# Int8 cross-attention: values rounded in one VectorE pass into 8-bit integers and turned in pairs, a second bank for chunk 0's products, six probability rows

## The edit

Values are rounded by VectorE alone: one pass per 1024 tokens multiplies by the inverse scale and writes 8-bit integers, the conversion at the output doing the rounding. GpSimd's part is gone. `vq` shrinks to 4096 bytes a partition, and pairs of bytes are turned as one bf16 element, so that a chunk has four turns instead of eight; ScalarE's copy takes bytes in and writes two token groups in bf16. All of chunk 0's odd product tiles, value tiles too, go to `spare`. The freed memory makes a sixth `prob` row. `wq` takes the place of `vq` and that row, and the output weights `wp` are loaded over the score rows, after the last unit's second piece, instead of over `vq` after the last value turn. In the order, value turn m stands two slots behind rounding m.

```diff
-    NPR = 5
+    NPR = 6
+    NV = SC // 1024
...
-        rows = [st.sb(f"rows{i}", [P, 1024]) for i in range(NP)]
+        rows_all = st.sb("rows", [P, SC])
+        rows = [rows_all[:, i * 1024:(i + 1) * 1024] for i in range(NP)]
...
-        prob = [st.sb(f"prob{i}", [P, SC], U8) for i in range(NPR)]
-        vq = st.sb("vq", [P, SC], BF16)
+        both = st.sb("both", [P, 2 * SC], U8)
+        prob = [st.sb(f"prob{i}", [P, SC], U8) for i in range(NPR - 1)] + [both[:, SC:]]
+        vq = both[:, 0:SC].bitcast(mybir.dt.int8)
...
-        wq = vq[:, :].bitcast(F32).rearrange("p (k n) -> p k n", n=DM)
+        wq = both[:, :].bitcast(F32).rearrange("p (k n) -> p k n", n=DM)
...
+        def value_pairs(e):
+            return part(e).bitcast(mybir.dt.int8).rearrange("p (b d z) -> p b d z", b=4, z=2)
...
         def product_bank(tile):
             what, c, n = tile
-            return spare if what == "key product" and c == 0 and n % 2 else vp
+            return spare if c == 0 and n % 2 else vp
...
-        wp = wq
+        wp = rows_all[:, 0:KC * DM].rearrange("p (k n) -> p k n", n=DM)
...
-                    elif what == "value turned" and x == CC - 1 and i == NS - 1:
-                        sp.wait_ge(s_b, use_b["value turned", CC - 1, NS - 1] + 1)
+                    elif what == "score" and x == NU * CC - 1 and i == NP - 1:
+                        sp.wait_ge(s_ad, use_a["score", x, 1] + 1)
                         sp.wait_ge(s_kw, CC * NS)
                         sp.dma_start(wp, A["x_wp"]).then_inc(s_wp, 16)
...
-                def round_values(c, piece):
-                    pool.wait_ge(s_vs, c + 1)
-                    cols = slice((piece - 1) * (SC // 4), piece * (SC // 4))
...
-                    link(pool.tensor_scalar(vT[:, cols], vT[:, cols], vstat[:, NS + 1:NS + 2], ROUND_INT, ALU.mult, ALU.add))
-                    pool.tensor_scalar(vq[:, cols], vT[:, cols], ROUND_INT, None, ALU.subtract).then_inc(s_vp, 1)
...
-                    mm = pe.matmul(vp[:, :], wv[:, kc, :], ctxT[:, kc, j * 512:(j + 1) * 512],
+                    mm = pe.matmul(product_bank(("value product", c, j))[:, :], wv[:, kc, :], ctxT[:, kc, j * 512:(j + 1) * 512],
                                    start=(kc == 0), stop=(kc == KC - 1))
...
                 def turn_values(c, m):
-                    if m < NS // 2:
-                        pe.wait_ge(s_vq, 2 * c + m // 2 + 1)
-                    else:
-                        pe.wait_ge(s_vp, 2 * c + m // 2 - 1)
+                    pe.wait_ge(s_vq, NV * c + m + 1)
...
                         mm = pe.transpose(part(e)[:, j * P:(j + 1) * P],
-                                          vq[:, (4 * m + j - j % 2) * P + j % 2:(4 * m + j - j % 2 + 2) * P:2], C["ident16"][:, :])
+                                          vq[:, (4 * m + j) * 2 * P:(4 * m + j + 1) * 2 * P].bitcast(BF16), C["ident16"][:, :])
...
-                    act.copy(values[c % 2][:, 4 * m:4 * m + 4, :].rearrange("p a b -> p (a b)"), part(e)).then_inc(s_ba, 1)
+                    act.copy(values[c % 2][:, 8 * m:8 * m + 8, :].rearrange("p (b z) d -> p b d z", z=2), value_pairs(e)).then_inc(s_ba, 1)
...
-                    cols = slice((piece - 1) * (SC // 4), piece * (SC // 4))
-                    link(dve.tensor_scalar(vT[:, cols], vT[:, cols], inv_v, ROUND_INT, ALU.mult, ALU.add))
-                    link(dve.tensor_scalar(vq[:, cols], vT[:, cols], ROUND_INT, None, ALU.subtract))
-                    dve.sem_inc(s_vq, 1)
+                    cols = slice(piece * 1024, (piece + 1) * 1024)
+                    dve.tensor_scalar(vq[:, cols], vT[:, cols], inv_v, None, ALU.mult).then_inc(s_vq, 1)
...
-        for piece in range(5):
-            place(ready + (piece - 1 if piece in (1, 2) else 0), "value rounded", c, piece)
-        for m in range(ns):
-            place(ready + 3 + m // 2, "value turned", c, m)
+        for m in range(half):
+            place(ready + m, "value rounded", c, m)
+            place(ready + m + 2, "value turned", c, m)
```

More of the change, by code:

```diff
@@ L1349, in int8_cross_attention_stage @@
                  "dve v_done v_copied summed sums_copied fold k_done k_kept "
-                 "eps var std normed x_turned xT_act xT_dve q_done q_kept q_rounded projected value_scale values_pool pool")
+                 "eps var std normed x_turned xT_act xT_dve q_done q_kept q_rounded projected")
         (s_a, s_ad, s_exp, s_b, s_ba, s_bd, s_vq, s_kw, s_ks, s_pk, s_sc,
          s_dve, s_vm, s_vc, s_sum, s_sumc, s_fold, s_kd, s_kk,
-         s_eps, s_var, s_std, s_norm, s_xt, s_xa, s_xd, s_qm, s_qk, s_qr, s_xo, s_vs, s_vp, s_pool) = (st.sem(n) for n in names.split())
+         s_eps, s_var, s_std, s_norm, s_xt, s_xa, s_xd, s_qm, s_qk, s_qr, s_xo) = (st.sem(n) for n in names.split())
         s_wq, s_wp = st.sem("wq_loaded"), st.sem("wp_loaded")
@@ L1416, in _ @@
             def _(pool):
-                link = Chain(pool, s_pool).after
                 pool.memset(eps[:, :], EPS).then_inc(s_eps, 1)
@@ L1423, in _ @@
                     pool.tensor_tensor(fold[:, :], fold[:, :], C["ident"][:, k * HD:(k + 1) * HD], ALU.add).then_inc(s_fold, 1)
-                def round_values(c, piece):
-                    pool.wait_ge(s_vs, c + 1)
-                    cols = slice((piece - 1) * (SC // 4), piece * (SC // 4))
-                    if c >= 1:
-                        pool.wait_ge(s_b, use_b["value turned", c - 1, NS - 1] + 1)
-                    pool.wait_ge(s_vc, c * NS + 2 * piece)
-                    link(pool.tensor_scalar(vT[:, cols], vT[:, cols], vstat[:, NS + 1:NS + 2], ROUND_INT, ALU.mult, ALU.add))
-                    pool.tensor_scalar(vq[:, cols], vT[:, cols], ROUND_INT, None, ALU.subtract).then_inc(s_vp, 1)
[L1434 to L1437, removed]
             @block.tensor
@@ L1565, in weigh @@
                     if j == 0:
-                        evacuated(pe, ("value turned", h // HC, NS - 1))
+                        evacuated(pe, ("value turned", h // HC, NV - 1))
                         if h == 0:
-                            pe.wait_ge(s_kk, NS)
+                            pe.wait_ge(s_vc, NS)
                         if h >= 1:
@@ L1658, in keep_values @@
                     if c >= 1:
[L1659 to L1662, removed]
+                        act.wait_ge(s_vq, NV * (c - 1) + j // 2 + 1)
                     act.wait_ge(s_vm, c * NS + j + 1)
-                    act.activation(vT[:, j * 512:(j + 1) * 512], vp[:, :], ACT.Identity, bias=vbias[:, 0:1]).then_inc(s_vc, 1)
+                    act.activation(vT[:, j * 512:(j + 1) * 512], product_bank(("value product", c, j))[:, :], ACT.Identity, bias=vbias[:, 0:1]).then_inc(s_vc, 1)
                 def keep_keys(c, n):
@@ L1790, in round_values @@
                         link(dve.tensor_scalar(s_v, peak_v, 1.0 / 127.0, 1e-8, ALU.mult, ALU.max))
+                        link(dve.reciprocal(inv_v, s_v))
                         if c >= 1:
[L1792 to L1799, removed]
-                    cols = slice((piece - 1) * (SC // 4), piece * (SC // 4))
-                    link(dve.tensor_scalar(vT[:, cols], vT[:, cols], inv_v, ROUND_INT, ALU.mult, ALU.add))
-                    link(dve.tensor_scalar(vq[:, cols], vT[:, cols], ROUND_INT, None, ALU.subtract))
-                    dve.sem_inc(s_vq, 1)
+                            dve.wait_ge(s_b, use_b["value turned", c - 1, NV - 1] + 1)
+                    cols = slice(piece * 1024, (piece + 1) * 1024)
+                    dve.tensor_scalar(vq[:, cols], vT[:, cols], inv_v, None, ALU.mult).then_inc(s_vq, 1)
                 def keep_score(u, p):
```

## The computation

```python
def _fq_sym(x, axis):
    s = jnp.max(jnp.abs(x), axis=axis, keepdims=True) / 127.0
    s = jnp.maximum(s, 1e-08)
    q = jnp.clip(jnp.round(x / s), -127.0, 127.0) * s
    return x + jax.lax.stop_gradient(q - x)
...
kv = (cond @ Wkv + bkv).reshape(1, -1, 2, H, hd)
...
q = _fq_sym(q, axis=-1)
k = _fq_sym(k, axis=-1)
v = _fq_sym(v, axis=2)
attn = jnp.einsum('bhqd,bhkd->bhqk', q, k)
attn = jax.nn.softmax(attn.astype(jnp.float32), axis=-1)
attn = _fq_unsigned(attn, axis=-1)
out = jnp.einsum('bhqk,bhkd->bhqd', attn, v)
```

## Where the time went without the edit

| | us |
|---|---|
| median of 3 runs | 2424.61 |
| lowest and highest of them | 2419.82, 2425.92 |
| profiled execution, its own time | 2418.43 |
| profiled execution, span | 2416.6 |
| in it busy: TensorE | 2177.4 (90%) |
| VectorE | 1727.4 (71%) |
| ScalarE | 1135.9 (47%) |
| GpSimd | 427.5 (18%) |

### Profiler output for the unedited kernel

One profiled execution on the slowest core, in us unless ns is written; L12 is line 12 of the kernel. 1 busy time (PEld: TensorE's weight loads), 2 busy tenths in 40 slices (PEclk: granted clock), 3 DMA queues, 4 the chain that ended last, 5 costly groups with the idle time before them and its releaser, 6 DMA issues. The chain is left out here.

```text
span 2416.6 us, 29996 instructions
## 1 busy us (share of the span) xinstructions
PE 2177.4 (90%) x10840; PEld 1497.3 (62%) x10840; DVE 1727.4 (71%) x3453; ACT 1135.9 (47%) x1821; POOL 427.5 (18%) x320
## 2 busy tenths in 40 slices
PE   3789999999999999987899698789989689899998
PEld 2566666666666666555777346365665267687786
DVE  7858877777777768977899686487787843745444
ACT  5743465656666666653333111367777733111111
POOL 6400033333333333433000000011010100000000
PEclk9899999999999999999899799999999889899999
DMA  4341100010100010002435501245334442756651
GB/s 144 118 170 36 49 18 31 9 31 9 31 9 31 9 31 9 14 1 92 161 140 183 201 1 41 66 86 98 78 79 94 100 157 75 275 218 231 234 217 68
DMA packets 66051, 220.17 MB, mean 91 GB/s; under 512 B 7600, under 2 KB 12976, under 8 KB 55664
## 3 DMA queue, kind: packets, MB, share of 16 engines
q1 hardware_dynamic: 65904, 218.25, 27.9%
HBM read 208.27 MB, written 9.96 MB: 90 GB/s over the span
## 5 line engine op out<-in xcount | busy, mean ns | idle before, releaser
L411 PE MATMUL wide_a<-wide_w,ctxT 128*128 128x256 f32 (+1 forms) x2048 | 437.0, 367 | 2.3 <-POOL wide_eps L380 2.3
L411 PEld LDWEIGHTS wide_a<-wide_w,ctxT 128*128 128x128 f32 x2048 | 368.1, 191 | 76.3 <-issue 35.7
L393 POOL TENSOR_TENSOR wide_sums<-wide_sums,wide_s 128x512 f32<-128x512 f32 x224 | 301.4, 1345 | 461.7 <-ACT wide_s L541 448.6
L436 PE MATMUL wide_scores<-wide_q,wide_keysT 128*128 128x512 f32 x512 | 239.4, 605 | 12.0 <-ACT wide_s L537 12.0
L446 PE MATMUL wide_o<-wide_s,wide_values 128*128 128x512 f32 x512 | 232.4, 597 | 3.5 <-ACT wide_s L541 3.5
L537 ACT COPY wide_s<-wide_scores 128x512 f32<-128x512 f32 x256 | 148.4, 585 | 175.4 <-PE wide_scores L436 165.0
L1816 DVE CUSTOM_DVE_ANT_0 int_kept<-int_a,int_rows 128x1024 f32<-128x1024 f32 x128 | 155.7, 1221 | 55.7 <-PE int_a L1547 44.0
L436 PEld LDWEIGHTS wide_scores<-wide_q,wide_keysT 128*128 128x128 f32 x512 | 88.1, 189 | 148.2 <-ACT wide_s L537 87.3
L599 DVE TENSOR_TENSOR wide_top<-wide_top,wide_s 128x512 f32<-128x512 f32 x240 | 165.6, 690 | 15.2 <-ACT wide_s L537 9.4
L2275 PEld LDWEIGHTS moe_bank<-moe_xb,moe_gate_up 128*128 128x128 f32 (+1 forms) x1536 | 162.0, 183 | 8.3 <-issue 8.3
L2275 PE MATMUL moe_bank<-moe_xb,moe_gate_up 128*128 128x96 f32 (+1 forms) x1536 | 162.6, 266 | 4.3 <-issue 4.3
(11 more groups left out here) (413 smaller groups left out, 3839.6 us busy)
## 6 DMA issues: line engine op xcount, KB each, us to landing
moe_gate_up<-hbm_m_gu SPq DMA_DIRECT2D x34, 1408.0 KB, 6.0
int_rows<-key_scales SPq DMA_DIRECT2D x64, 512.0 KB, 5.5
moe_down<-hbm_m_down_a SPq DMA_DIRECT2D x34, 512.0 KB, 6.9
causal_wqkv<-hbm_wqkv SPq DMA_DIRECT2D x8, 1536.0 KB, 6.3
ctxT<-hbm_ctxT SPq DMA_DIRECT2D x4, 2048.0 KB, 16.0
ctxT<-hbm_wproj SPq DMA_DIRECT2D x8, 1024.0 KB, 7.8
ctxT_again<-hbm_ctxT SPq DMA_DIRECT2D x4, 2048.0 KB, 20.8
wide_unit<-hbm_ffn_units SPq DMA_DIRECT2D x27, 256.0 KB, 2.6
```

The costliest lines, as they stand in the source:

```text
L393: ins = pool.tensor_tensor(sums[0][:, :], before, part[:, j, :], ALU.add)
L411: mm = pe.matmul(a[h][:, j, cols], ctxT[:, kc, t * P:(t + 1) * P], w[g % 2][:, kc, cols], start=(kc == 0), stop=(kc == KC - 1))
L436: pe.matmul(sp_[j % 2][:, :], keysT[:, j, :], q[:, :], start=True, stop=True).then_inc(s_s, 1)
```

## Expected

TensorE was taken to set the pace in the int8 stage, with nothing running beside it. The second bank's 9 us and the value turns' 5 us, other terms 0, took 2424.6 to 2410 us, range 2400 to 2420.

## Measured

Run time went up by 0.63%.

The changed kernel takes 2439.35 us (median of 4 runs, 2436.07 to 2439.69) against 2423.67 us before (median of 4 runs): the ratio is 1.0063, with a 95% interval of 1.0046 to 1.0081. It is slower by about 15 us, where 14 us less were forecast.

The account below looks back on a forecast made before the run.

Parts of the forecast that it names:

- the second bank: Chunk 0's value products: TensorE no longer waits for ScalarE's copy between value tiles; nearly all returns, 9 us.
- the value turns: Value transposes in the int8 stage: 64 instead of 128, with half the round trips through two transpose banks; 5 us.
- the waits for the rounding: TensorE's matmul and load sides waiting on VectorE's rounding, 28.5 us, overlapping: they mostly stay.
- VectorE's passes: Value rounding: 1400 ns beside GpSimd, 694 without; four passes a chunk gain a few tenths of a us each at best.
- the sixth row: Sixth probability row: removes a wait the trace doesn't show, since exponentials wait for VectorE's shift; 0 us.
- the later load of the output weights: Output weights loaded later still have some 15 us before their use; 0 us.
- the slow side: 8-bit rounding passes or ScalarE's strided copies cost double, 16 x 1.4 us more on VectorE: about 2438 us; chance 0.05.
- the shortest of VectorE's passes: Value rounding before the change: a VectorE pass takes 694 ns without GpSimd beside it, against 1400 ns with it.

## Looking back

### Why the prediction was wrong

The main cause of the measured outcome is ScalarE's copy of the turned values. The change turns pairs of bytes, and the copy takes the pairs apart by writing alternately into two token groups 256 bytes apart. One such copy takes 4714 ns for 1024 elements; with the same elements walked in the output's order it takes 1012 ns, and the whole kernel 2392.3 us in place of 2439.4. It is the output's order and not the input's: with the bytes still read in order and only the writing changed, the copy took 1012 ns as well. In the kernel before, with no other part of the change, the alternating walk alone (there on both sides of the copy) cost 41 us. The 16 copies keep ScalarE busy 74.5 us in place of some 16, and about 45 us of it reach the end: the stage takes 509.5 us as changed and 464.6 us with the copy in order.

- **The forecast said that the second bank takes TensorE's waits out of chunk 0's value products, 9 us.** Right in mechanism and close in size. With the bank alone the stage is 9.7 us shorter in the profiled execution, and the kernel takes 0.9947 of the time before (0.9929 to 0.9965, 8 to 17 us).
- **It said that the value turns gain 5 us, by half the transposes and half the round trips through the two transpose banks.** This is the step that failed. It counted the round trips and left out their length: each now carries a copy that holds its bank for 4.7 us instead of 0.6. TensorE waited 16.2 us for such copies before turns of values, and 10.9 and 9.7 us before turns of probabilities and keys; before the change these waits were 1.9 us in all, and with the copy in order they are 2.3. A copy that was off the path while it took 0.6 us sets the path at 4.7, since TensorE runs its steps in order and has only two such banks.
- **The same step was too small without the copy's cost.** With the copy in order the changed kernel takes 0.9883 of the time before, and 0.9947 with the bank alone, so the rest of the change, in the main the value work, is worth about 15 us, not 5. The kernel with the bank and one unpaired pass on VectorE, with no pass on GpSimd, stood at 0.9906, between the two. The forecast had the waits for the rounding mostly stay; TensorE's two sides waited 28.5 us for it before and 20.8 with the copy in order.
- **It said that VectorE's passes gain a few tenths of a microsecond each at best, since they were slow only beside GpSimd.** About right: its 16 passes over the values took 19.1 us in all before and take 12.0 now, 0.4 us less each. A chain became shorter too: before, GpSimd's last piece of chunk 3 ended 9.3 us after the scale was known (1887.55 + 2.77 - 1880.98); with the copy in order VectorE's last piece ends 3.9 us after it (1857.5 + 0.75 - 1854.3). What this is worth was not measured by itself.
- **It said that the sixth row and the later load of the output weights give nothing.** Right for the row: with five rows the kernel took 2392.5 us, with six 2392.3. The later load was not tried by itself; in the changed kernel it was issued at 1946.3 us and the first product that uses it began at 1966.3, which leaves it 20 us.
- **It named the slow side too, gave it a chance of 0.05, and priced it too low.** The strongest way to a slower end was an 8-bit pass or a strided copy at double cost, 1.4 us more each. The strided copy it was, at 3.7 us more each; the 8-bit pass cost no more than a bf16 one (748 against 752 ns). That this case was put at 2438 us and 2439.4 was measured is luck: it reckoned 22 us more on VectorE against 9 gained, while the runs show some 45 us lost by ScalarE's copies against about 29 gained by the rest.

The forecast also took the shortest of VectorE's passes, 694 ns, for one without GpSimd beside it. The timeline of the kernel before shows such a pass inside one of GpSimd's:

```profile
1882.85 3.52 POOL L1432 TENSOR_SCALAR int_vq<-int_vT 128x1024 bf16<-128x1024 f32 x1
...
1884.78 0.69 DVE L1802 TENSOR_SCALAR int_vq<-int_vT 128x1024 bf16<-128x1024 f32 x1
```

The Trainium skill, "SBUF — State Buffer", section "Who interferes with whom", says that a VectorE operation in a two-port mode and one on GpSimd shut each other out for a whole instruction. The trace agrees in part: VectorE's passes to bf16 had a median of 1400 ns while GpSimd had a part in the rounding, and 748 ns to 8-bit integers or 752 ns to bf16 once GpSimd had none. It does not agree with the whole instruction, since the pass above began and ended between GpSimd's 1882.85 and 1886.37.

The clock takes part in the loss but did not start it. In the 30 us behind chunk 3's scale the granted clock is 0.83 in the kernel before, 0.54 in the changed kernel and 0.77 with the copy in order; TensorE had idled 3.95 and 5.53 us for the copies there. Over the whole stage these are the windows of the changed kernel and of the kernel with the copy in order (us; then busy us and instructions of TensorE, its weight loads, VectorE, ScalarE and GpSimd; granted clock, DMA share, GB/s):

```profile
1464.10:1973.60 509.50, 418.90 (x2886) 268.31 (x2928) 350.76 (x702) 355.23 (x356) 4.70 (x6) 0.89 0.36 76
```

```profile
1460.90:1925.50 464.60, 408.07 (x2928) 259.99 (x2928) 349.75 (x702) 298.87 (x356) 4.70 (x6) 0.93 0.40 83
```

The work of TensorE is the same in both (2928 weight loads each; 42 matmul records are missing from the first trace). Its idle time is 90.6 us against 56.5, its busy time 418.9 against 408.1. So, as an estimate from these two rows, about 34 of the 45 us are waiting and about 11 are the same matmuls running longer at the lower clock.

### What to carry to other kernels

An access pattern is part of an instruction's price. When a change gives an evacuation a new walk, look for a row with the same walk; if there is none, take its duration as unknown, and work out what the engine behind it does if it takes several times as long. Where data must be interleaved or taken apart, let the output run contiguously and let the input or the next reader step: steps of two bytes on the PSUM input and steps of two elements on TensorE's weight loads cost nothing here.

A small buffer pool can make a cheap step critical. Here two banks served all turns; half as many evacuations, each 4.7 us long in place of 0.6, cost 45 us. So ask how long one evacuation holds its bank, and not only how many there are.

### What the runs showed of the hardware

ScalarE's copy into SBUF slows by 3.6 ns an element when successive 2-byte outputs lie 256 bytes apart: 4714 against 1012 ns for 1024 elements from bytes, 2419 at the least against 586 ns for 512 from bf16. In the second pair the input hopped too, and the median was 2769 ns, 4.3 ns an element. The Trainium skill, "Advanced Engine Details and Errata", section "SBUF Cachelines", says that accesses which land on another 16-byte line each time are penalised, and that two hits on a line are needed to hide the memory's latency. The slow walk is such a case, as it changes line with every element, and the trace agrees with the penalty; where the threshold lies was not tried, since no run used a shorter hop.

VectorE's single pass that multiplies and writes 8-bit integers from fp32 takes 748 ns for 1024 elements, as much as the same pass to bf16 (752 ns).
